# Image values once per tile, and the products with the values one batch later

**Profiler page.** One profiled execution on the slowest core, in us unless ns is written; L12 is line 12 of the kernel. 1 busy time (PEld: TensorE's weight loads), 2 busy tenths in 40 slices (PEclk: granted clock), 3 DMA queues, 4 the chain that ended last, 5 costly groups with the idle time before them and its releaser, 6 DMA issues.

```text
span 834.1 us, 16986 instructions
## 1 busy us (share of the span) xinstructions
PE 743.6 (89%) x5330; PEld 576.9 (69%) x5331; DVE 467.6 (56%) x1208; ACT 378.3 (45%) x877; POOL 355.1 (43%) x310
## 2 busy tenths in 40 slices
PE   3998932999999999978999999769999999999991
PEld 2767921666666666656677777558888888888881
DVE  5896989433333333316767575874555544555541
ACT  5896665333333333333544444734433444434440
POOL 3449951123223223111566555112655555555431
PEclk9996975999999999987999999889999999999997
DMA  9960045142212112142122121621322322333234
GB/s 268 416 251 2 1 139 158 21 109 30 33 25 31 32 25 32 19 131 98 52 56 72 52 76 51 231 70 38 50 45 47 51 44 45 50 51 51 36 36 143
DMA packets 37178, 66.03 MB, mean 79 GB/s; under 512 B 3776, under 2 KB 29360, under 8 KB 35568
## 3 DMA queue, kind: packets, MB, share of 16 engines
q1 hardware_dynamic: 23696, 46.90, 16.8%
q0 software_dynamic: 13248, 18.21, 13.8%
q10 hardware_dynamic: 192, 0.38, 0.1%
HBM read 44.83 MB, written 23.35 MB: 82 GB/s over the span
## 4 chain that ended last, share of the span: by engine, by line
PE 76%; DVE 15%; ACT 4%; issue 2%; DMA 1%; POOL 1%; POOLq 0%; SPq 0%; DVEq 0%
PE PS L782 15%; PE PS L975 14%; PE PS L988 14%; PE PS L800 8%; PE PS L1342 5%; PE PS L790 3%; DVE tops L728 2%; PE PS L1357 2%; PE PS L1338 2%; PE PS L1348 2%; PE PS L960 1%; PE PS L1378 1%; PE PS L1377 1%; PE PS L1391 1%; DVE h L2465 1%
## 5 line engine op out<-in xcount | busy, mean ns | idle before, releaser
L782 PE MATMUL PS<-X,Y 128*128 x576 | 133.8, 383 | 1.5 <-DVE Y L880 1.5
L1154 POOL DMA_INDIRECT sum<-X,dest x45 | 88.6, 1968 | 97.0 <-ACT X L1057 81.2
L988 PE MATMUL PS<-X 128*128 x720 | 125.8, 273 | 1.9 <-ACT X L1057 1.9
L975 PE MATMUL PS<-X 128*128 128x256 f16 (+1 forms) x768 | 122.6, 265 | 0.7 <-issue 0.6
L1047 ACT ACTIVATE X<-PS,X 128x256 f32<-128x256 f32 (+1 forms) x192 | 72.6, 461 | 103.4 <-PE PS L975 100.3
L946 POOL DMA_INDIRECT sum<-Y,dest x24 | 38.0, 1585 | 148.3 <-ACT Y L857 148.3
L975 PE MATMUL PS<-X,Y 128*128 128x256 f16 (+1 forms) x384 | 100.1, 264 | 0.0
L782 PEld LDWEIGHTS PS<-X,Y 128*128 128x128 f16 x576 | 56.8, 99 | 60.7 <-issue 4.0
L891 DVE SCALAR_TENSOR_TENSOR Y<-PS,Y 128x512 f32<-128x512 f32 x48 | 36.0, 750 | 111.4 <-PE PS L782 111.2
L988 PE MATMUL PS<-Y,X 128*128 x360 | 98.2, 273 | 0.0
L975 PEld LDWEIGHTS PS<-X 128*128 x768 | 71.8, 97 | 10.7 <-issue 1.3
(11 more groups left out here) (389 smaller groups left out, 1425.3 us busy)
## 6 DMA issues: line engine op xcount, KB each, us to landing
X<-in_w_dram SPq DMA_DIRECT2D x11, 1024.0 KB, 17.1
stage<-in_w_dram SPq DMA_DIRECT2D x16, 512.0 KB, 3.5
sum<-h SPq DMA_DIRECT2D x2, 2048.0 KB, 7.6
xs<-Y SPq DMA_DIRECT2D x2, 1040.0 KB, 5.8
xs<-Y SPq DMA_DIRECT2D x2, 1032.0 KB, 5.6
h<-in_txt_dram SPq DMA_DIRECT2D x2, 1024.0 KB, 17.3
Y<-in_patches_dram SPq DMA_DIRECT2D x3, 672.0 KB, 8.3
sum<-h SPq DMA_DIRECT2D x2, 768.0 KB, 6.3
```

The lines of the kernel that those rows point to most:

```text
L782: ins = nc.tensor.matmul(PS[:, 2 * u + s, 0:F0], x_[:, slot, k, :], w_[:, at_:at_ + F0], start=(n == 0), stop=(n == 3 * KC - 1))
L975: ins = nc.tensor.matmul(PS[:, 2 * s + c // 2, (c % 2) * T1:(c % 2) * T1 + tokens], part[:, off:off + P], x_[:, slot, k, 0:tokens], start= ...
L988: ins = nc.tensor.matmul(PS[:, 4 + a, 0:D], h_[:, s, c, a * P:(a + 1) * P], part[:, off:off + D], start=(s == 0 and c == 0 and n == 0), st ...
L1154: nc.gpsimd.indirect_dma_start(out=sum1, out_offset=bass.IndirectOffsetOnAxis(ap=dest[:, i:i + 1], axis=0), in_=y1buf[:, u % 2, i - first_ ...
```

**Starting point.**

| quantity | value |
|---|---|
| median of 3 runs | 837.05 us |
| profiled execution | 835.93 us, span 834.1 us |
| granted TensorE clock, mean | 0.944 |
| PE busy | 743.6 us (89%) |
| DVE busy | 467.6 us (56%) |
| ACT busy | 378.3 us (45%) |
| POOL busy | 355.1 us (43%) |

**Computes.**

```python
Q = _rope(x @ Wq.T + bq)
K = _rope(x @ Wk.T + bk)
V = x @ Wv.T + bv
A = jnp.einsum('btd,bsd->bts', Q, K) / jnp.sqrt(jnp.float32(C))
causal = jnp.tril(jnp.ones((T, T), dtype=bool))
A = jnp.where(causal, A, -jnp.inf)
A = jax.nn.softmax(A, axis=-1)
out = jnp.einsum('bts,bsd->btd', A, V)
return out @ Wf.T + bf
```

**Modification.** The values of an image tile (111 rows of three sequences) are made once, by a full 128-row product into bank 5, in place of three 37-row products. The probabilities stand zero-padded in their places in 128 x 128 buffers, so that the products with image values use the whole tile, and the image rows' own product is made once per tile instead of once per batch. The router's base columns of the image rows come with these values. On TensorE the text values follow the keys at once, the products with the values are those of the batch before, and the transposes of the probabilities come last. VectorE rotates the next queries before it normalises, and adds the text of the batch before after the keys' rotation. The zeroed buffers are cleared after layer 0's last tile, and the first expert's bias product is split in two.

```diff
--- before.py
+++ after.py
@@ -320,17 +319,20 @@
         rest1 = end.take([E1, D])
         rx = Region(X, XE)
         xnF = rx.take([IT + 2, D])
-        xTi = rx.take([KC, PB * IMG])
+        xTi = rx.take([KC, IT, P])
         xTb = rx.take([2, KC, SEQ])
         qkT = rx.take([2, 2, KC, SEQ])
         qT, kT = qkT[:, :, 0], qkT[:, :, 1]
         tcos = rx.take([2, KC, SEQ])
         tsin = rx.take([2, KC, SEQ])
-        vb = rx.take([2, 2, PAY1])
+        vb = rx.take([PER, PAY1])
         sA1, sB1 = rx.take([SEQ]), rx.take([IMG])
-        pA, pB = rx.take([SEQ]), rx.take([IMG])
-        pT1, pT2 = rx.take([P]), rx.take([P])
-        pTi = rx.take([PER, IROWS])
+        pT1 = rx.take([2, P])
+        zeros_at = rx.at
+        pA, pB = rx.take([PER, PAD + SEQ]), rx.take([PER, P])
+        pT2, pTi = rx.take([PER, P]), rx.take([2, P])
+        vbi = rx.take([2, PAY1])
+        zeros = X[:, zeros_at:rx.at]
         nmax, smax, psum_ = (rx.take([2]) for _ in range(3))
         rsum = rx.take([2, 2])
 
@@ -1282,21 +1286,20 @@
             for b in range(BATCH):
                 body(b, b % 2)
 
-        def bias_out(pe, e):
-
-            n = 0
-            for c in range(F1 // P):
+        def bias_out(pe, e, parts=range(F1 // P)):
+
+            n = 3 * parts[0]
+            for c in parts:
                 off = e * W1N + KC * F1 + c * D
                 for g_, w_ in ((gbh, w1h), (gbh, w1l), (gbl, w1h)):
                     left = g_[:, e * (F1 // P) + c:e * (F1 // P) + c + 1].broadcast_to([P, P])
                     ins = nc.tensor.matmul(PS[:, C_BANKS[e // 2], (e % 2) * D:(e % 2 + 1) * D], left,
                                            w_[:, off:off + D], start=(n == 0), stop=(n == 3 * (F1 // P) - 1))
                     n += 1
-            if e % 2:
+            if e % 2 and n == 3 * (F1 // P):
                 ins.then_inc(c_psum, 1)
 
...
@@ -1328,70 +1331,70 @@
                     ins = beside(b - 2)
                 ins.then_inc(xn_tr, 1)
 
-            def project(b, slot, between=None):
+            def project(b, slot):
 
                 pe.wait_ge(xTb_copied, b + 1)
                 pe.wait_ge(xTb_image, b + 1)
-                wait_from(pe, v_copied, b)
                 for bank, w_, done in ((0, wq, q_psum), (1, wk, k_psum)):
-                    for k in range(KC):
-                        nc.tensor.matmul(PS[0:IMG, bank, SIDE:SIDE + HALF], xTb[:, slot, k, 0:IMG],
-                                         wvx[:, k, bank * HALF:(bank + 1) * HALF], start=(k == 0), stop=(k == KC - 1))
                     for m in range(KC):
                         for k in range(KC):
                             ins = nc.tensor.matmul(PS[:, bank, m * SEQ:(m + 1) * SEQ], w_[:, k, m * P:(m + 1) * P],
                                                    xTb[:, slot, k, :], start=(k == 0), stop=(k == KC - 1))
                     ins.then_inc(done, 1)
-                if between:
-                    between()
+
+            def text_values(b, slot):
+
+                wait_from(pe, v_copied, b)
                 for k in range(KC):
                     ins = nc.tensor.matmul(PS[:, 2, 0:PAYV], xTb[:, slot, k, IMG:SEQ], wvx[:, k, :],
                                            start=(k == 0), stop=(k == KC - 1))
                 ins.then_inc(v_psum, 1)
 
+            def image_values(n):
+
+                pe.wait_ge(xTi_copied, n + 1)
+                wait_from(pe, vi_copied, n)
+                if n >= 2:
+                    pe.wait_ge(h3_added, ADDED_IMAGE[n - 2])
+                for k in range(KC):
+                    ins = nc.tensor.matmul(PS[:, 5, 0:PAYV], xTi[:, k, n, :], wvx[:, k, :], start=(k == 0), stop=(k == KC - 1))
+                ins.then_inc(vi_psum, 1)
+
             def scores(b, slot):
 
                 pe.wait_ge(rope_done, 2 * b + 2)
-                for o_, q0, q1, k1 in ((0, IMG, SEQ, SEQ), (SEQ, 0, IMG, IMG)):
+                for o_, q0, k1 in ((0, IMG, SEQ), (SEQ, 0, IMG)):
                     for m in range(KC):
-                        ins = nc.tensor.matmul(PS[0:q1 - q0, 3, o_:o_ + k1], qT[:, slot, m, q0:q1], kT[:, slot, m, 0:k1],
+                        ins = nc.tensor.matmul(PS[:, 3, o_:o_ + k1], qT[:, slot, m, q0:q0 + P], kT[:, slot, m, 0:k1],
                                                start=(m == 0), stop=(m == KC - 1))
                 ins.then_inc(s_psum, 1)
 
-            def transpose_p(b, slot):
+            def transpose_p(b):
+
+                part = b % PER
                 pe.wait_ge(p_normed, b + 1)
-                if known(b, 0):
+                if b == 0:
                     pe.wait_ge(xTi_copied, 2)
-                nc.tensor.transpose(PS[:, 4, 0:P], pA[:, IMG:SEQ], k_ident)
-                nc.tensor.transpose(PS[0:IMG, 4, P + IMG:P + SEQ], pA[:, 0:IMG], k_ident)
-                nc.tensor.transpose(PS[0:IMG, 4, P:P + IMG], pB[0:IMG, :], k_ident[0:IMG, 0:IMG]).then_inc(pt_psum, 1)
+                nc.tensor.transpose(PS[:, 4, 0:P], pA[:, part, (part + 1) * IMG:(part + 1) * IMG + P], k_ident)
+                nc.tensor.transpose(PS[:, 4, P:2 * P], pA[:, part, 0:P], k_ident)
+                nc.tensor.transpose(PS[:, 4, 2 * P:3 * P], pB[:, part, :], k_ident).then_inc(pt_psum, 1)
 
             def values(b, slot):
 
-                if b == 0:
-                    pe.wait_ge(prep_copied, 4)
+                n, part = b // PER, b % PER
                 pe.wait_ge(pt_copied, b + 1)
                 pe.wait_ge(v_copied, b + 1)
+                pe.wait_ge(vi_copied, n + 1)
                 if b:
                     pe.wait_ge(h3_added, ADDED_TEXT[b - 1])
-                nc.tensor.matmul(PS[:, 6, 0:PAY1], pT2[0:IMG, :], vb[0:IMG, slot, 1, :], start=True, stop=False)
-                ins = nc.tensor.matmul(PS[:, 6, 0:PAY1], pT1, vb[:, slot, 0, :], start=False, stop=True)
-                if b in IMAGE_BASE:
-                    n = IMAGE_BASE.index(b)
-                    pe.wait_ge(xTi_copied, n + 1)
-                    for k in range(KC):
-                        ins = nc.tensor.matmul(PS[0:IROWS, 6, PAY1:PAYV], xTi[:, k, n * IROWS:(n + 1) * IROWS], wr1[:, k, :],
-                                               start=(k == 0), stop=(k == KC - 1))
-                ins.then_inc(pr_psum, 1)
-
-                n, part = b // PER, b % PER
-                if part == 0 and n:
-                    pe.wait_ge(h3_added, ADDED_IMAGE[n - 1])
-                last = part == PER - 1 or b == BATCH - 1
-                ins = nc.tensor.matmul(PS[0:IROWS, 5, 0:PAY1], pTi[0:IMG, part, :], vb[0:IMG, slot, 1, :],
-                                       start=(part == 0), stop=last)
-                if last:
-                    ins.then_inc(pr_psum, 1)
+                nc.tensor.matmul(PS[:, 6, 0:PAY1], pT2[:, part, :], vbi[:, n % 2, :], start=True, stop=False)
+                nc.tensor.matmul(PS[:, 6, 0:PAY1], pT1[:, slot, :], vb[:, part, :], start=False, stop=True).then_inc(pr_psum, 1)
+                if part == PER - 1 or b == BATCH - 1:
+                    pe.wait_ge(vi_copied, min(n + 2, IT))
+                    if n == IT - 1:
+                        pe.wait_ge(h3_added, ADDED_IMAGE[n - 1])
+                    nc.tensor.matmul(PS[:, 5, 0:PAY1], pTi[:, n % 2, :], vbi[:, n % 2, :], start=True, stop=True)\
+                        .then_inc(pr_psum, 1)
 
             def prepare_logits():
 
@@ -1433,23 +1436,29 @@
             image(0)
             text(0, 0)
             project(0, 0)
+            text_values(0, 0)
+            image_values(0)
             image(1)
             text(1, 1)
 
             def batch(b, slot):
                 scores(b, slot)
                 if b < BATCH - 1:
-                    project(b + 1, 1 - slot, lambda: transpose_p(b, slot))
-                else:
-                    pe.wait_ge(v_copied, BATCH)
+                    project(b + 1, 1 - slot)
+                    text_values(b + 1, 1 - slot)
+                if b:
+                    values(b - 1, 1 - slot)
+                if b < BATCH - 2:
+                    text(b + 2, slot)
+                if b == BATCH - 1:
                     pe.wait_ge(gb_split, 1)
                     pe.wait_ge(stage_free, AHEAD + 2 * W1N // CW)
-                    bias_out(pe, 0)
-                    transpose_p(b, slot)
-                if b < BATCH - 2:
-                    text(b + 2, slot)
-                values(b, slot)
+                    bias_out(pe, 0, range(0, F1 // P // 2))
+                transpose_p(b)
+                if b % PER == PER - 1:
+                    image_values(b // PER + 1)
             heads(pe, batch)
+            values(BATCH - 1, (BATCH - 1) % 2)
...
@@ -1478,29 +1485,34 @@
                 act.wait_ge(s_max, b + 1)
                 nc.scalar.activation(nmax, smax, ACT.Copy, scale=-SCALE).then_inc(max_negated, 1)
                 act.wait_ge(max_negated, b + 1)
-                nc.scalar.activation(pA, sA1, ACT.Exp, bias=nmax[:, 0:1], scale=SCALE, accum_out=psum_[:, 0:1])
```

(102 more changed lines are left out.)

**Forecast.** The prediction took TensorE, busy back to back, to bound the stage: 26.1 + 1.8 - 10.3 - 1.6 = 16.0 us less turns 837.05 into 821.0 us, and 1 us for stalls makes about 822.0 us, range 817 to 827 us.

**Outcome.** New time over old: 0.9827, so faster.

The changed kernel takes 822.4 us (820.7 to 823.26, four executions) against 837.2 us before: a ratio of 0.9827, with a 95% interval of 0.9803 to 0.9852, 14.8 us less.

A forecast was written before the change was run, and what follows sets the result against it.

The forecast's parts named there:

- TensorE bound the stage before, so its work comes off the end: Batches of the stage: TensorE busy for all 68 us from 450 to 518 us, so removed TensorE work shortens the kernel.
- The removed products, less the added ones, are worth 16.0 us: TensorE over 16 batches: 26.1 and 1.8 us removed, 10.3 us of full-size products and 1.6 us of wider transposes added.
- the six base products: TensorE's base products, counted as removed at 0.30 us each, 1.8 us in all.
- the full-size ones: Six full image-value groups at 1.09 us and six image products at 0.62 us, 10.3 us added on TensorE.
- A batch of about 6.9 us: Length of one batch after the change, down from 8.54 us, said to leave the rotation little room.
- The rotation ends 2.8 us after the key projection and holds, narrowly: Within a batch: rotation needs about 2.8 us, TensorE work behind the key projection covers about 3.2 us; 1 us allowed for stalls.
- Start and end cancel: Batch 1's earlier rotation gains about 1 us; text 14 after the last normalisation delays the closing VectorE chain about 1 us.
- The stated way to the other side: Rotation chain sets the batch, TensorE waits 1.2 us in each of 16 batches, 19 us, giving 840 us; chance of slower 0.02.

**Why the time was right and the account of it was not.**

The forecast was 822.0 us and 822.4 us were measured. Errors of opposite sign lie under it.

**TensorE bound the stage before, so its work comes off the end: right for the kernel before.** It was busy for all 68 us of a stretch at a granted clock of 1.00, and work taken from it shortened the kernel.

**The removed products, less the added ones, are worth 16.0 us, and everything else in the batch keeps its price: this step failed.** The forecast counted the image values of each batch (1.01 us), the image product of each batch (0.62 us) and the six base products as removed and the full-size ones as added, about 1.0 us a batch in all, and put the effect of the new shapes on the products beside them at nothing. The main cause of the measured gain is that missing term: the stationary operands became 128 deep and 128 wide. With the kernel before left as it was, nothing removed and nothing reordered, and only its 37-row and 37-column operands padded to 128, the time was 817.39 us against 835.82 us, a ratio of 0.9782 (0.9738 to 0.9825); the change itself has 0.9827 (0.9803 to 0.9852). With the padded shapes the text values, whose operands were not touched, fell from 1.09 to 0.89 us, the query and key projections, not touched either, from 1.32 to 1.12 us each, the two products of the probabilities with the values (one padded, one not) from 0.63 and 0.64 to 0.44 us each, and the batch from 8.54 to 7.32 us, while the padded image values themselves cost the same in sum (0.98 instead of 1.01 us). In the kernel before, weight loads stand idle for 0.17 to 0.35 us at most changes between small and full operands; with the padding none is left in the batch compared. The Trainium skill says in TensorEngine Tiling (Array Packing), Key Properties: "Mode switching requires drain". The trace agrees in so far as the products beside a small operand are the slower ones; whether the small products ran in another mode, and whether a drain is what happens inside TensorE, no run here shows.

In the mean of the twelve batches from the fourth on, TensorE was busy 8.42 us a batch before, 7.20 us with the padding alone and 6.31 us in the changed kernel. So the shapes took 1.2 us off its work, and the removal with the new order, which the forecast had priced at 1.0 us, took 0.9 us more. Only 1.42 of these 2.1 us became time, as the next steps show. That 822.0 us was hit is luck: these twelve batches gained 17.1 us where 1.0 us a batch gives 12, and the rest of the kernel lost 1.9 us where the forecast's sum leaves about 3 us of gain.

**A batch of about 6.9 us: right in size, by luck, and wrong in kind.** The figure is the 8.54 us of a batch less the 1.63 us removed; it leaves out the added products, and the forecast's own net of 1.0 us would have made it about 7.4 us in the mean, where 7.00 us are measured. The forecast took it for TensorE's work. That work is 6.27 us in the tenth batch, because the other products had become shorter (the text values 0.89 us instead of the 1.09 us they were priced at). The batch takes 6.91 us because TensorE then waits 0.64 us for the rotation. Doing the text values twice, 0.89 us more for TensorE in each batch, left the time at 821.39 us.

**The rotation ends 2.8 us after the key projection and holds, narrowly: this failed too.** The text values begin behind the key projection at 461.92 us, and GpSimd's second addition ends at 464.54 + 0.88 = 465.42 us, 3.5 us later. The term that was mis-sized is the normalisation, now between the two rotations: 0.90 us, where the forecast allowed 0.5 us for it (2.8 us instead of the 2.3 us of the kernel before). It had no term for what GpSimd's addition, which now begins just before the normalisation, does to it. With GpSimd's addition held back until the normalisation was done it took 0.23 us again, and the kernel 813.75 us, about 8.6 us under the change. With the normalisation put behind both rotations the kernel took 816.6 us; there it still took 0.89 us, and the transposes waited 4.8 us in all for it.

**Start and end cancel: wrong by about 2 us.** The start of the rotation did gain: the first two batches take 1.2 and 0.8 us less. But the third takes 10.9 us instead of 8.6, so that the first three, for which the forecast had also counted the saving on TensorE, take 28.7 us where they took 28.4; that the stretch ends 0.7 us earlier is due to the first scores, which start 1.0 us earlier. In the third batch the chain runs through the moments on VectorE, in which one operation on 18 columns takes 2.00 us beside a subtraction on GpSimd:

```profile
406.69 2.13 POOL L1591 TENSOR_TENSOR Y<-stage,X 128x1024 f16<-128x1024 f32 x1
406.85 2.00 DVE L2306 TENSOR_SCALAR rs<-mv 128x18 f32<-128x18 f32 x1
```

The same line on other, similarly small operands takes 0.18 us in the median. The stretch from the last scores to the first gather lost 2.6 us, of which 1.8 us is one operation of VectorE on 88 columns, 0.25 us before and 2.05 us after. The timeline of the changed kernel:

```profile
505.89 2.19 POOL L1591 TENSOR_TENSOR Y<-stage,X 128x1024 f16<-128x1024 f32 x1 [2.58 <-ACT X L1520]
...
506.13 2.05 DVE L1730 TENSOR_TENSOR rc<-rc,ra 128x88 f32<-128x88 f32 x1
```

It began 0.24 us after a subtraction on GpSimd and ended 0.1 us after it. That this is the cause in these two places was only read from the trace, not tried.

**The stated way to the other side, that the rotation chain sets the batch, is what happened.** It did not make the kernel slower, because TensorE's work had fallen by more than was counted (8.42 to 6.31 us a batch) and the chain is 6.91 us long, well under the 8.54 us that a batch took before.

So the account in numbers of the spans: 17.1 us from twelve batches, 0.7 us from the stretch ahead of them, 2.6 us lost at the end, 15.2 us in all. What the image values made once per tile are worth by themselves was not separated, and no run removes them with the old shapes. In the changed kernel most of the work they take off TensorE turns into waiting, and padding alone did as well. With GpSimd's addition held back more of it turns into time: the batches take 6.45 us against 7.24 us with the padding alone, and the kernel 813.75 us (811.1 to 814.78) against 817.39 us (816.11 to 818.5).

**What to carry to other kernels.**

In a chain of small products, compare the time of one product behind a neighbour of its own shape with its time behind one of another shape: padding small operands with zeros to 128 x 128 was worth 18.4 us here (835.82 to 817.39 us), and the padded image values themselves took no longer (0.98 us against 1.01). Price what is removed and what remains with the shapes that will stand beside them, since part of a product's interval belongs to its neighbours. When TensorE's share gets shorter, add up the next chain through VectorE and GpSimd before counting on the rest, and look at what runs on GpSimd while a short VectorE operation on that chain runs.

**What the runs showed of the hardware.**

Some VectorE operations with all their operands in SBUF took until the end of a GpSimd operation that had started first. The normalisation of 37 x 37 numbers took 0.90 us beside an addition of 0.89 us and 0.23 us without it; the operation on 88 columns took 2.05 us beside a subtraction of 2.19 us and 0.25 us in the kernel before. A reduction of 37 x 37 numbers in SBUF was not held: it began 0.38 us into such a subtraction of 2.13 us and took 0.18 us. The rotation's four operations, which take one input from PSUM, kept 0.37 us each beside the same addition in the run in which it was held back behind the normalisation. The Trainium skill states in SBUF — State Buffer, Who interferes with whom, that VectorE and GpSimd share a pair of ports, which a VectorE instruction needs when it has two SBUF inputs or runs in a 2-port mode, and that whoever issues first holds it for the whole instruction while the other blocks. The trace agrees in these rows: the 88-column operation has two inputs in SBUF, and the normalisation is a tensor_scalar, which by that section can enter a 2-port mode. Whether it did, no run here shows. That GpSimd's addition is what held the normalisation, the same run shows: with the addition out of its way the normalisation took 0.23 us.

A wait can buy time: holding the addition of GpSimd back by about 0.3 us (it starts 0.42 instead of 0.08 us behind the rotation of the queries) took 0.66 us off a VectorE operation on the path in each batch.
